# Reordering copies, rounding pieces and prologue work in a fused attention and FP4 feed-forward layer

### Which function is being tuned?

```python
g = x @ Wg.T + bg;  v = x @ Wv.T + bv              # 16 heads of 8
corr = g.g / (|g_i| |g_j|) * m                     # m: j <= i and j >= i - 128
corr = (corr + 1) / 2
denom = mean_j(corr) + 0.5
fit = 1 / (denom * sum_i(1 / denom))
attn = softmax(where(m, corr * fit, -1e10))
x = layernorm(x + (attn @ v) @ Wo.T + bo)
gate, up = fp4(x) @ fp4(w_gate).T, fp4(x) @ fp4(w_up).T
x = layernorm(x + fp4(silu(gate) * up) @ fp4(w_down).T)
```

### Which lines change?

GpSimd: the constants and part of the memsets of the values' and hq's padding come before the pipeline's loop, the bias pieces move from step -2 to step -1, and in steps t >= 0 the cast of B's high piece comes after the first Newton step instead of after the third. ScalarE: the copy of A^T moves ahead of the exponentials of pair 2 and the layer norm, and the copy of x^T (xaT) ahead of the copy of the values' product. Prologue: the scores and exponentials of batch 0's first two pairs move from step 0 into step -1, batch 1's norms start earlier, the bias by the bf16 rows begins with batch 3 instead of batch 2, and the weight conversion and its transposes move one step later.

```diff
@@ -401,38 +401,39 @@
-            def constants():
...
-                pool.wait_ge(c_pool, 14)
...
+            pool.memset(ones16[:, :], 1.0).then_inc(c_pool, 1)
+            pool.memset(bias16[:, :], 0.0).then_inc(c_pool, 1)
+            pool.memset(mhalf[:, :], -0.5).then_inc(c_pool, 1)
+            pool.memset(mask16[:, :], 0.0).then_inc(c_pool, 1)
+            pool.wait_ge(c_pool, 14)
+            band(mask16, MASKED)
+            for k in range(2):
+                pool.tensor_copy(pick[:, k], identf[:, :].rearrange("p (g e) -> p g e", e=VP)
+                                 [:, :, k * OW:(k + 1) * OW]).then_inc(c_pool, 1)
+            pool.memset(gv[:, :, :, H:2 * H, HD:OW], 1.0).then_inc(c_pool, 1)
+            pool.memset(gv[:, 0:2, :, H - 1:2 * H, OW:VP], 0.0).then_inc(c_pool, 1)
+            pool.memset(hq[:, :, I:HP], 0.0).then_inc(c_pool, 1)
...
+            def values_rest():
...
+                pool.memset(gv[:, 2:GVR, :, H - 1:2 * H, OW:VP], 0.0).then_inc(c_pool, 1)
...
+            def bias_rows():
...
-            def values_rest():
...
-                pool.memset(gv[:, :, :, H:2 * H, HD:OW], 1.0).then_inc(c_pool, 1)
-                pool.memset(gv[:, :, :, H - 1:2 * H, OW:VP], 0.0).then_inc(c_pool, 1)
-                pool.memset(hq[:, :, I:HP], 0.0).then_inc(c_pool, 1)
...
@@ -485,16 +486,16 @@
                 if live(t + 2):
-                    newton(t + 2, (0, 1))
+                    newton(t + 2, (0, 1, 2) if t < 0 else (0,))
                 if live(t - 2):
                     rstd(t - 2, mv1, ve1, rstd1, nm1, nb1, s_ln1, 5 * (t - 2) + 5, s_rs1)
-                if live(t + 2):
-                    newton(t + 2, (2,))
                 if live(t + 1):
...
                     pool.tensor_copy(B16[:, :, 0:3:2, :], twice(Bf)).then_inc(s_Bhi, 1)
+                if live(t + 2) and t >= 0:
+                    newton(t + 2, (1, 2))
                 if live(t - 3):
@@ -503,9 +504,9 @@
                 if t == -2:
-                    constants()
+                    values_rest()
                 if t == -1:
-                    values_rest()
+                    bias_rows()
                 if live(t - 3):
@@ -563,13 +564,19 @@
-                exps(t, 0)
+                if t > 0:
+                    exps(t, 0)
                 if live(t - 3):
...
-                exps(t, 1)
+                if t > 0:
+                    exps(t, 1)
                 if live(t - 1):
                     values_out(t - 1, 1)
+                if live(t + 1):
+                    act.wait_ge(s_A, t + 2)
+                    need(act, s_sc, H * t)
+                    act.activation(AT[:, (t + 1) % 2].rearrange("p c t -> p (c t)"), WB16, ACT.Copy).then_inc(s_AT, 1)
@@ -577,10 +584,6 @@
                     ln_apply(y, rstd1, nb1, y1[:, (t - 2) % YR], s_y1)
-                if live(t + 1):
-                    act.wait_ge(s_A, t + 2)
-                    need(act, s_sc, H * t)
-                    act.activation(AT[:, (t + 1) % 2].rearrange("p c t -> p (c t)"), WB16, ACT.Copy).then_inc(s_AT, 1)
@@ -595,8 +598,6 @@
                 exps(t, 5)
-                if live(t):
-                    values_out(t, 0)
                 if live(t - 1) or live(t - 2):
@@ -607,8 +608,12 @@
                     act.activation(xaT[:, c0:c1], WC[:, c0:c1], ACT.Copy).then_inc(s_xac, 1)
+                if live(t):
+                    values_out(t, 0)
...
                 exps(t, 6)
+                if t == -1:
+                    exps(0, 0)
                 if live(t + 3):
@@ -624,6 +629,8 @@
                 exps(t, 7)
+                if t == -1:
+                    exps(0, 1)
                 if live(t - 4):
@@ -699,6 +706,8 @@
                     pe.wait_ge(s_gvc, x + 1)
+                    if x == 0:
+                        pe.wait_ge(c_pool, 23)
                 pe.wait_ge(s_exp, H * x + 4 * c + 4)
@@ -737,18 +746,17 @@
             for t in range(FIRST, LAST + 1):
-                if t == 0:
-                    pe.wait_ge(c_pool, 29)
-
-                scores(t, 0)
+                if t > 0:
+                    scores(t, 0)
                 if live(t - 3):
...
-                if t == 1:
+                if t == 2:
                     turn_gate_up_weights()
...
-                scores(t, 1)
+                if t > 0:
+                    scores(t, 1)
                 values(t - 1, 3)
@@ -789,6 +797,9 @@
                 scores(t, 5)
+                if t == -1:
+                    pe.wait_ge(c_pool, 17)
+                    scores(0, 0)
                 wc_last = ((t - 4, s_hqTc, NT * (t - 4) + 1), (t - 3, s_h, NT * (t - 3) + 2),
@@ -813,12 +824,12 @@
                     genes = WA[:, :].rearrange("p (n k) -> p n k", n=NT)[:, :, 0:D]
-                    if t < -1:
+                    if t < 0:
                         pe.matmul(genes, onesf[0:1, :], bgrow[:, :].rearrange("p (a d) -> p a d", a=1)
...
                     else:
-                        if t == -1:
-                            pe.wait_ge(c_pool, 26)
+                        if t == 0:
+                            pe.wait_ge(c_pool, 30)
                         pe.matmul(genes, ones16[:, :],
@@ -848,6 +859,8 @@
                 scores(t, 7)
+                if t == -1:
+                    scores(0, 1)
                 if live(t + 2):
@@ -1170,6 +1183,9 @@
                                       bc(rn[:, :], HD), ALU.mult).then_inc(s_gh, 1)
+                if t == -2:
+                    for k in range(3):
+                        gene_size(1, k)
                 if live(t - 3):
@@ -1198,6 +1214,8 @@
                     quant_x(t - 2, 8)
+                if t == 2:
+                    down_weights()
@@ -1242,25 +1260,23 @@
                     gate(t - 2, 0)
-                if live(t + 3):
+                if live(t + 3) and t != -2:
                     gene_size(t + 3, 0)
...
                     up(t - 2, 0)
-                if live(t + 3):
+                if live(t + 3) and t != -2:
                     gene_size(t + 3, 1)
...
                     dve.tensor_copy(bias[:, :], WC[:, 0:2 * D]).then_inc(c_dve, 1)
-                if t == -1:
+                if t == 0:
                     weights_to_scale()
-                if t == 0:
+                if t == 1:
                     weights_exponent()
...
                     weights_scaled()
-                if t == 1:
-                    down_weights()
                 if t == B - 2:
```

More of the change, by code:

```diff
@@ L416, in constants @@
+            pool.memset(gv[:, 0:2, :, H - 1:2 * H, OW:VP], 0.0).then_inc(c_pool, 1)
[3 more added lines that the diff above has]
+            def bias_rows():
                 pool.wait_ge(c_dve, 2)
                 pool.tensor_copy(biasp[:, :], bias[:, :]).then_inc(c_pool, 1)
-                pool.wait_ge(c_pool, 20)
+                pool.wait_ge(c_pool, 24)
@@ L419, in constants @@
                 pool.tensor_copy(bias16[0:1, :], biasp[0:1, :]).then_inc(c_pool, 1)
                 pool.tensor_tensor(biasr[:, :], bias[:, :], biasp[:, :], ALU.subtract).then_inc(c_pool, 1)
-                pool.wait_ge(c_pool, 22)
+                pool.wait_ge(c_pool, 26)
                 pool.tensor_copy(biasp[:, :], biasr[:, :]).then_inc(c_pool, 1)
-                pool.wait_ge(c_pool, 23)
+                pool.wait_ge(c_pool, 27)
                 pool.tensor_copy(bias16[32:33, :], biasp[32:33, :]).then_inc(c_pool, 1)
-                pool.wait_ge(c_pool, 24)
+                pool.wait_ge(c_pool, 28)
@@ L426, in constants @@
                 pool.tensor_tensor(biasr[:, :], biasr[:, :], biasp[:, :], ALU.subtract).then_inc(c_pool, 1)
-                pool.wait_ge(c_pool, 25)
+                pool.wait_ge(c_pool, 29)
                 pool.tensor_copy(bias16[64:65, :], biasr[64:65, :]).then_inc(c_pool, 1)
-                pool.wait_ge(c_pool, 26)
-            def values_rest():
-                pool.memset(gv[:, :, :, H:2 * H, HD:OW], 1.0).then_inc(c_pool, 1)
-                pool.memset(gv[:, :, :, H - 1:2 * H, OW:VP], 0.0).then_inc(c_pool, 1)
-                pool.memset(hq[:, :, I:HP], 0.0).then_inc(c_pool, 1)
+                pool.wait_ge(c_pool, 30)
```

### What did one profiled run look like?

One profiled execution on the slowest core, in us unless ns is written; L12 is line 12 of the kernel. 1 busy time (PEld: TensorE's weight loads), 2 busy tenths in 40 slices (PEclk: granted clock), 3 DMA queues, 4 the chain that ended last, 5 costly groups with the idle time before them and its releaser, 6 DMA issues.

```text
span 412.8 us, 8902 instructions
## 1 busy us (share of the span) xinstructions
PE 337.1 (82%) x2963; PEld 201.6 (49%) x2963; DVE 279.6 (68%) x820; ACT 222.7 (54%) x498; POOL 182.0 (44%) x465
## 2 busy tenths in 40 slices
PE   6347768798989898989898989898989899866652
PEld 4223334354546565646565646565645556534332
DVE  1445453347768696968696968696769698897651
ACT  2114535546466767665766666666476667612220
POOL 3864250505345546373636362636255322443241
PEclk9995869889899999998999999999799999975555
DMA  4000000000000101010101010100000000000000
GB/s 110 25 26 2 14 2 1 27 2 25 2 29 2 38 2 40 2 41 1 40 2 41 1 41 2 39 2 28 0 28 2 27 2 26 14 4 10 14 13 16
DMA packets 12404, 7.62 MB, mean 18 GB/s; under 512 B 1026, under 2 KB 12356, under 8 KB 12356
## 3 DMA queue, kind: packets, MB, share of 16 engines
q1 hardware_dynamic: 12356, 7.03, 6.0%
HBM read 4.93 MB, written 2.10 MB: 17 GB/s over the span
## 4 chain that ended last, share of the span: by engine, by line
PE 67%; ACT 11%; DVE 9%; issue 6%; POOL 5%; DMA 0%; ACTq 0%; SPq 0%; POOLq 0%; DVEq 0%
PE OT L708 13%; PE S L687 9%; PE WC L728 7%; PE S L691 6%; PE WD L787 6%; PE WD L729 5%; PE WB L735 5%; PE WA L813 4%; PE WA L722 4%; ACT AT L583 3%; ACT Pm L544 3%; PE WB L862 2%; ACT xaT L609 2%; ACT y L550 2%; PE WC L799 1%
## 5 line engine op out<-in xcount | busy, mean ns | idle before, releaser
L544 ACT ACTIVATE Pm<-S 128x384 f32<-128x384 f32 x256 | 111.9, 492 | 89.6 <-PE S L691 89.5
L687 PE MATMUL S<-mask,ident 128*128 128x384 f16 x256 | 67.2, 346 | 7.9 <-ACT Pm L544 7.8
L708 PE MATMUL OT<-Pm,gv 128*32 128x256 f32 (+1 forms) x1024 | 59.6, 354 | 0.0
L472 POOL TENSOR_TENSOR hq<-hm,hs 128x352 f32<-128x352 f32 x32 | 25.2, 788 | 75.1 <-DVE hm L1070 74.9
L691 PE MATMUL S<-BT,AT 32*128 32x256 f16 (+1 forms) x512 | 44.8, 254 | 0.0
L708 PEld LDWEIGHTS OT<-Pm,gv 128*32 128x32 f32 x1024 | 28.0, 114 | 22.6 <-issue 9.6
L1046 DVE SCALAR_TENSOR_TENSOR hh<-th,WC 128x352 f32<-128x352 f32 x32 | 16.6, 519 | 31.8 <-ACT th L562 31.8
L728 PE MATMUL WC<-wguT,xaT 128*128 128x352 f32 x64 | 30.1, 555 | 8.4 <-ACT xaT L609 4.2
L691 PEld LDWEIGHTS S<-BT,AT 32*128 32x128 f16 x512 | 14.5, 93 | 44.2 <-issue 44.2
L687 PEld LDWEIGHTS S<-mask,ident 128*128 128x128 f16 x256 | 19.1, 100 | 31.1 <-issue 15.8
L787 PE MATMUL WD<-wdT,hqT 128*128 128x128 f32 (+1 forms) x192 | 32.1, 329 | 1.7 <-ACT hqT L590 1.7
(11 more groups left out here) (145 smaller groups left out, 711.2 us busy)
## 6 DMA issues: line engine op xcount, KB each, us to landing
xT<-x_turned_dram SPq DMA_DIRECT2D x16, 128.0 KB, 2.4
x_res<-x_dram SPq DMA_DIRECT2D x16, 128.0 KB, 2.1
out_dram<-yo SPq DMA_DIRECT2D x16, 128.0 KB, 2.0
wf<-w_down_dram SPq DMA_DIRECT2D x1, 176.0 KB, 2.5
wgv<-wgv_dram SPq DMA_DIRECT2D x1, 128.0 KB
wf<-w_gate_dram SPq DMA_DIRECT2D x1, 128.0 KB, 2.2
wf<-w_up_dram SPq DMA_DIRECT2D x1, 128.0 KB, 2.2
woT<-wo_dram SPq DMA_DIRECT2D x1, 64.0 KB
```

Source lines behind the costliest of these rows:

```text
L472: pool.tensor_tensor(b3(hq[:, k, 0:I]), b3(hm[:, k]), bc(hs[:, k], QB), ALU.mult).then_inc(s_hq, 1)
L544: act.activation(Pm[:, group % PR, hd % 4, :], S[:, (H * x + hd) % 3, 0:SCW], ACT.Exp, scale=1.0 / ZS).then_inc(s_exp, 1)
L687: pe.matmul(S[:, bank, 0:SCW], ident16[:, :], mask16[:, :], start=True, stop=False)
L708: i = pe.matmul(OT[VP * g:VP * (g + 1), T - (q1 - q0):T], gv_flat[:, at:at + VP], Pm[:, (GROUPS * x + c) % PR, g, q0:q1], start=(kt == 0 a ...
```

### How long did it take before?

| | |
|---|---|
| median of 3 runs | 412.23 us (407.85 to 415.31) |
| the profiled execution: own time, span | 414.54 us, 412.8 us |
| mean granted TensorE clock | 0.889 of full |
| busy: TensorE, VectorE, ScalarE, GpSimd | 337.1, 279.6, 222.7, 182.0 us |
| busy in 200 to 220 us (20 us): TensorE, VectorE, ScalarE, GpSimd | 18.43, 16.19, 13.79, 10.60 us |
| TensorE's wait for the converted feed-forward weights (L664, released by L991) | 4.1 us, once |
| the chain that ended last, share of the span | TensorE 67%, ScalarE 11%, VectorE 9%, issue 6%, GpSimd 5% |

### Did it help?

New time over old: 0.950, so faster.

The changed kernel took 389.64 us, median of 4 runs (388.56 to 390.99), against 413.77 us of the kernel before beside it (407.85 to 415.57, 4 runs): a ratio of 0.950, 95% interval 0.940 to 0.961. On a second chip it took 391.75 us (388.53 to 392.89) against 415.78 us, a ratio of 0.940, interval 0.933 to 0.947. The ratios are taken from the faster runs of each kernel, and so are not the quotients of the medians.

What follows compares the result with a forecast made beforehand. TensorE was taken to bound the steady stretch, its chain broken by waits for ScalarE's copies of A^T and x^T. The sum was 412.2 - 14 (steady steps) - 6 (prologue) = 392 us, range 384 to 401.

Steps and rivals of the forecast that it cites:

- 14 us for the steady stretch: Steps after the prologue: moving three operations up was to save 1.15 us a step, about 14 us.
- 6 for the prologue: Prologue: GpSimd's constants and bias pieces leave the chain and batch 0's scores begin a step earlier, 6 us saved.
- a wait of 1.23 us for the copy of A^T: Steady step: TensorE's transposes of B wait for ScalarE's copy, 17.2 us over 14 steps; about 0.95 of 1.23 us saved.
- one of 0.30 us for that of x^T: Steady step: TensorE's gate matmul waits for ScalarE's copy, 4.2 us over 14 steps; the whole 0.30 us was to return.
- later exponentials: Steady step: two exponentials run about 1 us later, so the next scores wait some 0.3 us for a bank.
- ripples: Steady step: unspecified side effects, allowed for in taking the saving as 1.15 us a step.
- the claim that this cast must end earlier: Steady step: an earlier end of GpSimd's high piece of B keeps B's low piece ahead of the earlier transposes; no separate size.
- a wait of about 4 us for the converted weights: Prologue: with the weight conversion one step later, TensorE was still to wait about 4 us for it.
- the 5.7 that were counted: Prologue: chain through GpSimd's constants and bias pieces, 13.38 us to batch 1's Newton steps at 19.11; 5.7 us leave it.
- The way to the other side: Slower case: delayed exponentials cancel the steady gain, weight work stalls two steps, 5 to 6 us each; about 421 us, chance 0.02.

### Why was the prediction right, and where its sum was not?

**The outcome.** 392 us was forecast, with 384 to 401 as the range; 389.6 us was measured. The main cause is the one that was named: the three moves in the steady order, which take TensorE's waits for ScalarE's copies away. Put into the kernel before by themselves they give 395.9 us (394.75 to 396.01) where the kernel before took 409.66 to 420.66 us beside them, a ratio of 0.952 (interval 0.941 to 0.963); the whole change gives 0.950 on one chip and 0.940 on another. But the sum was 14 us for the steady stretch and 6 for the prologue, and it came out near the truth partly by luck, because an over-sized term met one that had been left out.

**The steady step, mis-sized.** The prediction took 1.15 us a step: a wait of 1.23 us for the copy of A^T and one of 0.30 us for that of x^T, less 0.28 us for later exponentials and 0.10 us for ripples. At the full clock the step went from 19.93 to 19.21 us: 0.72 us, or 8.6 us over 12 steps where 14 us had been forecast. Both waits did go. What failed is "with ripples I take 1.15": the cast of B was seen only as something that comes earlier. GpSimd now runs two of three Newton steps behind it, VectorE waits for them, and its rounding of x, which stands behind that wait in its order, ends later than TensorE wants it: a new wait of 0.43 us a step (2.6 us in the 6 steps between 144 and 264 us). That 1.15 less 0.43 gives just the 0.72 that was measured is an accident. The waits that went were 1.58 us a step (1.28 and 0.30); but in a step at the full clock TensorE's idle time fell by only 0.97 us, from 1.58 to 0.61, and its busy time rose by about 0.25 us, from 18.35 to 18.60. The new wait is the largest part of what was lost; the rest was not traced. A queue that has one thing moved up has another moved down, and only the first was costed.

**Each move, undone alone.** With the copy of A^T alone put back the step was 19.97 us, its whole gain lost, and the time 406.25 us. With the cast of B put back it was 19.54 us, since TensorE then waits 0.58 us a step for B's low piece; so the claim that this cast must end earlier was right, though no such wait stood on the chain before. With the copy of x^T put back it was 19.42 us, that is 0.20 where 0.30 was forecast. The three losses (0.76, 0.33, 0.20) add to more than the 0.72 that all bring together, since the waits in part stand in for one another: with the copy of A^T or the cast of B put back TensorE no longer waits for the rounded x, with the copy of x^T put back it still waits its 0.43 us.

**What the sum left out: the clock.** Over the same 12 steps, in one trace of each kernel, the gain was 16.7 us, not 8.6. The rest goes with TensorE's granted clock, a term that the sum put at nothing. In the kernel before it fell from 1.00 to 0.50 (from 2.4 to 1.2 GHz) time and again. One fall, first the transposes of B with the wait ahead of them (start us, us, engine, line, what, wait), then stretches of 2 us (length, busy time of TensorE, of its weight loads, VectorE, ScalarE, GpSimd, then the clock):

```profile
183.03 0.62 PE L735 MATMUL WB<-ident,B 128*128 128x128 f16 x8 [1.28 <-ACT AT L583]
```

```profile
181.00:183.00 2.00, 0.74 (x8) 0.20 (x6) 1.27 (x4) 2.00 (x5) 0.69 (x2) 1.00 0.03 8
183.00:185.00 2.00, 1.97 (x24) 1.75 (x28) 1.30 (x6) 1.50 (x4) 1.65 (x4) 0.92 0.00 0
185.00:187.00 2.00, 2.00 (x19) 0.53 (x11) 1.97 (x6) 0.00 (x0) 0.86 (x1) 0.50 0.03 8
187.00:189.00 2.00, 2.00 (x15) 1.99 (x14) 1.86 (x6) 1.79 (x3) 0.00 (x0) 0.72 0.01 4
```

TensorE waits 1.28 us for the copy of A^T up to 183.03 us, and soon after the clock is at one half for some 3 us, though TensorE is busy all through; this step took 21.45 us. The changed kernel ran the same stretches at 1.00. No step after batch 1's attention showed a fall with the steady moves alone, with the whole change on two chips, or with only the copy of x^T put back; with the copy of A^T left where it was, falls came in the kernel before, with only the new prologue, and with only that copy put back. So the falls went when these waits went, in one trace of each kernel. That the wait alone makes them is not shown. Of ten like steps of the kernel before only three fell, in the same places with only the new prologue; with only the copy of A^T put back, and the wait again 1.28 us a step, one late step fell instead of three; and with the cast of B put back, where TensorE waits 0.58 us at the same place, one early step ran at 0.78. The Trainium skill, page "TensorE: Matmul & The Clock Gate", section "A second HAM failure mode: psum-queue depth-cycling", tells of another kernel, whose short idle times between groups of matmuls made the clock swing between its two levels; this trace agrees in kind, with the 1.28 us above.

**The prologue.** Forecast: 6 us, because GpSimd's constants and bias pieces leave the chain, with a wait of about 4 us for the converted weights kept. The constants did leave it, but batch 1's Newton steps started at 15.55 us where they had started at 19.11, which is 3.6 us of the 5.7 that were counted: a memset of the values' padding, which the change moves one step earlier, now runs on GpSimd from 13.16 to 15.21 us, and VectorE's first operation on the seeds, which takes 0.18 us in other steps, lasted 2.34 us beside it and held the Newton steps back. The converted weights cost TensorE a wait of 2.2 us in one trace of the changed kernel and 3.4 in the other.

At the first transposes that bring batch 1's attention back, the first trace of the changed kernel is 7.1 us ahead of the kernel before and the second 3.8 (78.27 against 82.06 us). The stretch from batch 0's such transposes to batch 1's took 20.1 us with the old prologue (two traces) and 22.8 to 23.5 us with the new one (six traces). The weight conversion, which the new prologue does one step later, stands in that stretch now, so some 3 us of the lead at batch 0 look like work put off; no run took this piece by itself. The new prologue alone gave a ratio of 1.0005 (interval 0.992 to 1.009): its lead of 5.2 us at batch 0 was gone two steps later, in steps that ran at a mean clock of 0.85 and 0.78. Behind the steady moves, which hold the clock up from batch 1 on, some 2 to 6 us of it stay.

**The way to the other side.** Delayed exponentials were to starve the scores, and the weight work to stall two steps, for 421 us. TensorE's waits for exponentials between 75 and 306 us were 2.2 us in all, against 1.9 us before between 82 and 330 us: moving a copy of 1.02 us ahead of them added next to nothing to these waits. And the weight work brought one wait, the 2.2 us above, between 40 and 110 us, and none of 5 to 6 us for batch 2's B.

### What carries over to other kernels?

When an instruction is moved up in an engine's fixed order, follow what it pushes down to the engine that waits for that: the gain is at most the old waits less the new one (here 1.58 less 0.43 us, and 0.72 us was measured). Count the granted clock step by step before a steady rate is forecast: in one pair of traces this kernel, with a gap in TensorE's work in each step, lost as much in stretches at the lower clock as in the steps themselves (about 8 us each). And a lead won in a prologue counts only if the stretch behind it keeps it; test it both alone and together with the rest.

### What did the runs show of the hardware that was not expected?

The granted clock fell from 1.00 to 0.50 in steps whose longest TensorE wait was 1.28 us; in the step ahead of one such fall, from 163.7 to 183.6 us, TensorE had been busy for 18.33 of 19.9 us. Most steps with the same wait had no fall.

A small GpSimd operation stretched while VectorE ran an operation on two SBUF operands. In the changed kernel, a Newton product (128 x 32) on GpSimd beside a VectorE operation that reads one operand from PSUM (WD), and the next product of the same form beside one that reads both from SBUF (start us, us, engine, line, what):

```profile
205.72 0.52 DVE L1065 TENSOR_TENSOR h<-hh,WD 128x352 f32<-128x352 f32 x1
205.85 0.24 POOL L449 TENSOR_TENSOR nt<-rn 128x32 f32<-128x32 f32 x1
...
207.15 0.68 DVE L1175 TENSOR_TENSOR B<-Bf,B 128x512 f16<-128x512 f32 x1
207.21 0.72 POOL L449 TENSOR_TENSOR nt<-rn 128x32 f32<-128x32 f32 x1
```

0.24 us beside the first, 0.72 us beside the subtraction that makes B's low piece, and it ends just after it. It is so in each of the nine steps from 120 to 300 us: 0.24, 0.24 and 0.70 to 0.77 us for the three Newton steps. In the kernel before, the third Newton step stood ahead of the cast of B, and its first product took 0.24 us. So the move put some 0.48 us of this on the chain, about the size of the whole new wait; that the one makes the other was not tried. The Trainium skill, page "SBUF — State Buffer", section "Who interferes with whom", says that a VectorE instruction with two SBUF inputs contends with a GpSimd instruction that reads SBUF; the trace agrees, with 0.72 against 0.24 us.

It goes the other way too. At the start of the changed kernel VectorE's operation on the seeds stretched beside the memset that the change had moved there:

```profile
12.91 2.34 DVE L1026 TENSOR_SCALAR seed<-n 128x32 int32<-128x32 int32 x1
13.16 2.05 POOL L419 MEMSET gv<- 128x2346 f32 x1
```

The operation ends at 15.25 us, just behind the memset at 15.21; at 61.46 us the same operation took 0.18 us. On the second chip it took 2.33 us.
